# The normalised tokens turned to features by eight 64x64 products instead of two whole-array transposes

## The chip, the cores and the metric

The kernel runs on one core of a Trainium2 chip. The metric is the device time of one execution in microseconds, the median over runs.

## What is computed

64 clips of 375 steps x 16 frequencies go through one block of an audio tower. Each clip gives 45 tokens of 64 features; everything is fp32.

```python
h = layernorm(patches(x) @ W.T + b) * gamma + beta          # 45 tokens of 64 features a clip
h = h + causal_linear_attention(layernorm(h), Q, E)         # 8 heads: Omega = mask * (s Q s'), r = Omega (E s)
n = layernorm(h)
h = h + top2_of_6_experts(n)    # router: relu(n@rw1+rb1)@rw2+rb2, softmax, top 2, softmax of the two
                                # expert: relu(relu(n@w1+b1)@w2+b2)@w3+b3, weighted and summed
```

## The kernel before, in words

Eight clips form one batch (G = 8 batches, k = 0 to 7). A token-major tile holds four pairs of clips: one side of a pair on partitions 0 to 44, the other side on partitions 64 to 108, so ROWS = 109, with T = 45. Feature-major tiles hold 64 features on partitions 0 to 63 for one set of clips and on 64 to 127 for another. Nearly all products are written for 64x64 parts of TensorE's array, so that four of them, one for each part, lie side by side.

Each engine has a program of its own, written out by hand, and the engines meet through semaphores. The loop `for g in range(2, G - 1)` of TensorE mixes three batches in a turn: attention of batch g, the experts of batch k = g - 1, and the gates and last layer of batch k - 1 (and g - 3). The order around the change, in each turn of this loop:

- `qs_products(g, 1)` (L1107), then `last_layer(g - 3, 2)` (L1367), 16 products of 64x64 by 64 columns;
- `h_transposes(k)` (L1220), the changed function: it takes `a_n`, the normalised tokens that VectorE wrote (`normalise_a`, L773), and writes them feature-major into a PSUM bank;
- `omega_products(g, 0)` (L1134), which wait for the copies of `qs` out of PSUM by VectorE (L730) and ScalarE (L492);
- `omega_products(g, 1)`, then `h1_products(k, 0)` (L1277), which wait for `h_feat`, ScalarE's copy of the features (`h_feat_copy`, L514), and so on.

Batch 0 does `h_transposes` ahead of the loop, between `y_products(3)` (L1073) and `r_products(1, 1)` (L1179). Batch 7 does it after the loop, between `gate_spread(6, 1)` (L1336) and `keep_clock(2, om[1])` (L1025), which is two products of the identity with itself that nobody reads; `router_hidden(7)` (L1237) comes next and reads `h_feat`.

PSUM is one tensor of eight banks. `ring` is banks 0 and 1, `om` 2 and 3, `zb` 4 and 5, `ob` 6 and 7. The features of a batch went to `zb[0]`, in the last batch to `ring[0]`. `zb[0]` and `zb[1]` are also the banks of `gate_spread(k, 0)` and `(k, 1)`, whose readers are `weigh(k, 0)` and `weigh(k, 1)` (semaphores `h2_weighted[0]` and `[1]`).

A plain fp32 product shows in the profile as two matmul records and two weight loads, a transpose as one of each.

Of the kernel before, what the change touches and what calls it, by code (L numbers as in the profile page):

```python
# [5 lines left out]
def audio_tower(nc, x, tok_w, tok_b, tok_gamma, tok_beta, attn_q, attn_e, router_w1, router_b1,  # L6
# [9 lines left out]
    T = out.shape[1]  # L16
# [7 lines left out]
    G = CLIPS // GC  # L24
    N = GC * T
    NH = N // 2
    ROWS = 64 + T
# [11 lines left out]
    with ExitStack() as ctx:  # L39
        def sb(name, shape, dt=F32):  # L40
            return ctx.enter_context(nc.sbuf_tensor(name, shape, dt))

        def sem(name):
            return ctx.enter_context(nc.semaphore(name))
# [3 lines left out]
        ident = sb("ident", [128, 128])  # L48
# [70 lines left out]
        a_n = sb("a_n", [128, 2, 2, D])  # L119


        h_feat = sb("h_feat", [128, 2, 2, T])
# [20 lines left out]
        banks = ctx.enter_context(nc.psum_tensor("banks", [128, 8, 512], F32))  # L143
        RING, OM, ZB, OB = 0, 2, 4, 6
        ring = [banks[:, RING + i, :] for i in range(2)]
        om = [banks[:, OM + i, :] for i in range(2)]
        zb = [banks[:, ZB + i, :] for i in range(2)]
# [12 lines left out]
        def clips_of(bank, clips):  # L160
            return bank[:, 0:64 * clips].rearrange("p (c u) -> p c u", u=64)[:, :, 0:T]
# [29 lines left out]
        def gate_columns(part):  # L191
# [35 lines left out]
        r_in_psum, a_ready, a_centred, a_squared, a_var, a_rstd, a_normed, a_in_psum, h_feat_made = (  # L227
            sem(n) for n in ("r_in_psum", "a_ready", "a_centred", "a_squared", "a_var", "a_rstd", "a_normed",
                             "a_in_psum", "h_feat_made"))
# [15 lines left out]
        h2_weighted = [sem(f"h2_weighted{e}") for e in range(EP)]  # L245
# [4 lines left out]
        H2_BANKS = (ring, ob, om)  # L250
        LAST_H2_BANKS = (ring, om, zb)

        def h_bank(k):
            return zb[0] if k < G - 1 else ring[0]

        def gt_bank(k):
            return om[0] if k < G - 3 else ring[1]
# [193 lines left out]
        def _(act):  # L451
            eng = nc.scalar
# [57 lines left out]
            def h_feat_copy(k):  # L510
                act.wait_ge(a_in_psum, k + 1)
                if k:
                    act.wait_ge(h1_in_psum[EP - 1], k)
                eng.copy(h_feat[:].rearrange("p k c t -> p (k c) t"), clips_of(h_bank(k), 4)).then_inc(h_feat_made, 1)  # L514

            def rh_relu(k):
                act.wait_ge(rh_in_psum, k + 1)
# [71 lines left out]
            s_wrap(2)  # L589
            y_square(3)  # L590
            h_feat_copy(0)
            h1_relu(0, 0)
            h1_relu(0, 1)
# [10 lines left out]
            for g in range(2, G - 1):  # L604
                k = g - 1
                qs_copy(g, 1)
                if g == 2:
                    h2_relu(0, 1)
                h_feat_copy(k)
                h1_relu(k, 0)  # L610
                h1_relu(k, 1)
                z_copy(g, 0)
                z_copy(g, 1)
                h_square(g + 1)
                z_copy(g, 2)
                z_copy(g, 3)
                h2_relu(k, 0)
                h2_relu(k, 1)
                probs_exp(k - 1)
                h1_relu(k, 2)  # L620
                rh_relu(k)
                s_wrap(g + 1)
                h2_relu(k, 2)
                if has_output(g):
                    gate_t_copy(k - 1)
                if has_project(g):
                    y_square(g + 2)
                a_square(g)
                s_feat_copy(g + 1)
                if has_tokens(g):  # L630
                    x_copy(g + 3)
                l_exp(k)
                qs_copy(g + 1, 0)


            qs_copy(G - 1, 1)
            h_feat_copy(G - 2)
            h1_relu(G - 2, 0)
            h1_relu(G - 2, 2)
# [380 lines left out]
        def _(pe):  # L1020
            mm, tr = nc.tensor.matmul, nc.tensor.transpose
# [5 lines left out]
            def top(half):  # L1027
                return slice(64 * half, 64 * half + 64)
# [180 lines left out]
            def h_transposes(k):  # L1209
                pe.wait_ge(a_normed, k + 1)  # L1210
                if k == 0:
                    pe.wait_ge(z_copied[0], 2)
                elif k < G - 1:
                    pe.wait_ge(h2_made[2], k)
                if k == G - 1:
                    pe.wait_ge(h2_made[0], k)
                elif k >= 2:
                    pe.wait_ge(h2_weighted[0], k - 1)
                for j in range(2):
                    done = tr(h_bank(k)[:, 128 * j:128 * j + ROWS], a_n[0:ROWS, j, :, :].rearrange("p q d -> p (q d)"),  # L1220
                              ident[0:ROWS, 0:ROWS])
                done.then_inc(a_in_psum, 1)

            def router_hidden(k):
# [151 lines left out]
            for half in range(2):  # L1376
                done = tr(yb[0:128, D * half:D * (half + 1)], tokw_raw[:, BLK * half:BLK * (half + 1)],
                          ident[0:D, 0:D])
# [15 lines left out]
            for i in range(HP):  # L1394
                done = tr(yb[:, D * i:D * (i + 1)], e_raw[:, 128 * i:128 * (i + 1)], ident[0:D, 0:D])
# [26 lines left out]
            r_products(1, 0)  # L1422
            y_products(3)
            h_transposes(0)
            r_products(1, 1)
            pe.wait_ge(rest_loaded, REST_LOADED)
# [12 lines left out]
            for g in range(2, G - 1):  # L1439
                k = g - 1  # L1440
                qs_products(g, 1)
                if g >= 3:
                    last_layer(g - 3, 2)
                h_transposes(k)
                omega_products(g, 0)
                omega_products(g, 1)
# [29 lines left out]
            qs_products(G - 1, 1)  # L1476
            last_layer(G - 4, 2)
            h_transposes(G - 2)
            omega_products(G - 1, 0)
            h1_products(G - 2, 0)  # L1480
# [76 lines left out]
```

## Time and profile before

| | |
|---|---|
| median of 3 runs | 139.57 us (139.51 to 139.82) |
| profiled execution | 138.96 us, of which 137.2 us are the span from first to last instruction |
| TensorE matmul / weight load | 125.3 us (91%) / 103.8 us (76%) |
| VectorE / ScalarE / GpSimd | 96.8 us (71%) / 73.6 us (54%) / 49.0 us (36%) |
| instructions of TensorE | 2934 matmuls and 2934 weight loads of 6986 instructions |
| mean granted TensorE clock | 0.997 of 2.4 GHz |

The busy shares are of the span. A matmul's time runs from its start to a modelled end, so neighbouring matmuls overlap; how fast they follow each other is read from starts.

### The profile page before, as it was taken

The numbers are of one execution on the slowest core, as the hardware profiler recorded it, in microseconds if no ns is written. First come the engines' busy times: TensorE is split into PE (matmuls) and PEld (weight loads), VectorE is DVE, ScalarE is ACT, GpSimd is POOL, SyncE is SP. The second block draws the span as 40 slices with busy tenths as digits, with TensorE's granted clock in tenths as the row PEclk, the third lists the DMA queues.
The fourth block names the chain that finished last, engine by engine and source line by source line (L and its number), as shares of the span: only waits on it lengthen the run. The fifth ranks groups of instructions, "written<-read, shape, count | busy, mean of one in ns | idle before, by whom it ended". The sixth has DMA issues, their size and how long they took to land.

```text
span 137.2 us, 6986 instructions
## 1 busy us (share of the span) xinstructions
PE 125.3 (91%) x2934; PEld 103.8 (76%) x2934; DVE 96.8 (71%) x306; ACT 73.6 (54%) x209; POOL 49.0 (36%) x77
## 2 busy tenths in 40 slices
PE   4979789998988999999979999999998987999990
PEld 4769668767866788878857888788976965887890
DVE  0568387177555889888958796879887888695841
ACT  0322424616585984298427872786289355724720
POOL 7662823904445235423630555055603200020000
PEclk9999999999999999999999999999999999999998
DMA  3553323320000000120003000000100000000111
GB/s 79 123 99 66 30 41 79 65 52 7 0 7 0 5 7 0 34 53 5 5 11 78 5 5 16 18 5 0 25 11 5 2 20 11 5 5 5 32 27 29
DMA packets 12228, 3.67 MB, mean 27 GB/s; under 512 B 9190, under 2 KB 12198, under 8 KB 12198
## 3 DMA queue, kind: packets, MB, share of 16 engines
q1 hardware_dynamic: 12042, 3.15, 11.7%
q8 instruction: 23, 0.38, 1.2%
q10 hardware_dynamic: 156, 0.10, 0.3%
q14 instruction: 7, 0.06, 0.1%
HBM read 2.50 MB, written 0.74 MB: 24 GB/s over the span
## 4 chain that ended last, share of the span: by engine, by line
PE 74%; DVE 10%; issue 7%; ACT 4%; POOL 3%; DVEq 0%; POOLq 0%; ACTq 0%
PE banks L1367 9%; PE banks L1107 8%; PE banks L1134 8%; PE banks L1162 7%; PE banks L1296 6%; PE banks L1192 5%; PE banks L1277 5%; PE banks L1336 5%; PE banks L1073 4%; PE banks L1179 4%; PE banks L1025 4%; POOL st L380 2%; DVE omega L740 2%; PE banks L1357 2%; PE banks L1220 2%
## 5 line engine op out<-in xcount | busy, mean ns | idle before, releaser
L380 POOL TENSOR_TENSOR st<-st,minus_half 109x4 f32<-109x4 f32 x24 | 24.1, 1012 | 62.4 <-DVE st L677 62.4
L532 ACT ACTIVATE h<-banks,b_sb 128x360 f32<-128x360 f32 x24 | 12.6, 559 | 11.7 <-PE banks L1277 10.7
L548 ACT ACTIVATE h<-banks,b_sb 128x180 f32<-128x180 f32 x48 | 16.8, 433 | 1.4 <-PE banks L1296 0.8
L740 DVE TENSOR_TENSOR omega<-banks,causal 109x360 f32<-109x360 f32 x32 | 14.9, 525 | 2.3 <-PE banks L1134 2.3
L501 ACT COPY z_t<-banks 128x360 f32<-128x360 f32 x32 | 13.2, 473 | 5.3 <-PE banks L1162 5.3
L1367 PE MATMUL banks<-w_w,h2w 64*64 64x64 f32 (+1 forms) x768 | 15.1, 219 | 1.1 <-issue 0.9
L1367 PEld LDWEIGHTS banks<-w_w,h2w 64*45 64x45 f32 (+1 forms) x768 | 14.0, 126 | 2.4 <-issue 1.1
L730 DVE COPY qs<-banks 128x360 f32<-128x360 f32 x16 | 8.5, 530 | 8.4 <-PE banks L1107 8.2
L492 ACT COPY qs<-banks 128x360 f32<-128x360 f32 x16 | 7.4, 464 | 12.7 <-PE banks L1107 12.4
L1107 PE MATMUL banks<-s_feat,q_w 64*64 64x180 f32 x256 | 13.0, 318 | 1.0 <-issue 0.5
L1134 PE MATMUL banks<-qs,s_feat 64*64 64x180 f32 (+1 forms) x256 | 12.7, 320 | 1.1 <-DVE omega L740 0.8
L1162 PE MATMUL banks<-omega,s 45*64 45x180 f32 x256 | 13.1, 323 | 0.1
L852 DVE TENSOR_TENSOR h2w<-banks,h 128x360 f32<-128x360 f32 x24 | 11.4, 524 | 1.8 <-PE banks L1336 1.8
L1296 PE MATMUL banks<-h,w_w 64*64 64x180 f32 x192 | 11.0, 320 | 1.4 <-ACT h L532 1.4
L1073 PE MATMUL banks<-tokw_t,x_t 128*64 128x64 f32 (+1 forms) x256 | 10.5, 244 | 0.9 <-ACT x_t L463 0.9
L1134 PEld LDWEIGHTS banks<-qs,s_feat 64*64 64x64 f32 (+1 forms) x256 | 8.7, 125 | 3.2 <-DVE omega L740 1.1
L1073 PEld LDWEIGHTS banks<-tokw_t,x_t 128*64 128x64 f32 (+1 forms) x256 | 9.7, 149 | 1.7 <-ACT x_t L463 1.0
L1162 PEld LDWEIGHTS banks<-omega,s 45*64 45x64 f32 x256 | 8.7, 132 | 2.9 <-issue 1.5
L1277 PE MATMUL banks<-h_feat,w_w 64*64 64x180 f32 x192 | 10.8, 318 | 0.0
L1025 PE MATMUL banks<-ident 128*128 128x128 f32 x46 | 9.2, 350 | 1.7 <-POOL ident L364 1.7
L1107 PEld LDWEIGHTS banks<-s_feat,q_w 64*64 64x64 f32 x256 | 8.9, 132 | 1.9 <-issue 0.9
L1025 PEld LDWEIGHTS banks<-ident 128*128 128x128 f32 x46 | 7.6, 246 | 2.7 <-POOL ident L364 1.7
(121 smaller groups left out, 229.6 us busy)
## 6 DMA issues: line engine op xcount, KB each, us to landing
xin<-in_x_dram SPq DMA_DIRECT2D x16, 64.0 KB
out_dram<-hbuf SPq DMA_DIRECT2D x16, 45.0 KB, 1.8
w_w<-in_L_ffn_expert_w_dram SPq DMA_DIRECT2D x5, 96.0 KB, 2.5
xin<-in_x_dram SPq DMA_DIRECT2D x15, 28.0 KB
q_w<-in_L_attn_Q_dram SPq DMA_DIRECT2D x2, 128.0 KB, 2.9
e_raw<-in_L_attn_E_dram SPq DMA_DIRECT2D x1, 128.0 KB, 2.8
b_raw<-in_L_ffn_expert_b_dram SPq DMA_DIRECT2D x8, 1.5 KB
tokw_raw<-in_L_tok_W_dram ACTq DMA_DIRECT2D x1, 64.0 KB, 2.3
```

The lines of the kernel that those rows point to most:

```text
L380: eng.tensor_tensor(st[0:ROWS, 1, :], st[0:ROWS, 0, :], minus_half[0:ROWS, :], ALU.pow).then_inc(done, 1)
L501: eng.copy(z_t[:].rearrange("p h (u k c) t -> p u c k h t", u=2, c=2)[:, u, side], z_bank(k, u, side)[:, 0:N].rearrange("p (k h t) -> p k ...
L548: done = eng.activation(h2[k % 2][:, 2 * e + side, :], h2_bank(k, e, side), ACT.Relu, bias=b2_sb[:, 2 * e + side:2 * e + side + 1])
L740: eng.tensor_tensor(omega[0:ROWS, u, :, j].rearrange("p c h t -> p c (h t)"), banks[0:ROWS, om_first(k, u):om_first(k, u) + 2, NH * j:NH * ...
L1025: mm(bank[:, 0:128], ident[:], ident[:], start=True, stop=True)
L1073: done = mm(tb[clip_rows(side), D * p:D * (p + 1)], x_t[:, p, first:first + WIDTH[side]], tokw_t[:, chunk, :], start=chunk == 0, stop=chun ...
L1107: done = mm(QS_BANKS[u][half][top(par), NH * i:NH * (i + 1)], q_w[top(half), 2 * u + i, 64 * par:64 * par + 64], s_feat[top(half), clips, ...
L1134: done = mm(banks[clip_rows(side), om_first(k, u) + par, NH * j:NH * (j + 1)], s_feat[top(par), slot, 0:WIDTH[side]], qs[top(par), 2 * p + ...
L1162: done = mm(z_bank(k, u, side)[top(par), NH * j:NH * (j + 1)], s[k % 2][rows, 2 * u + j, :], omega[rows, u, par, j].rearrange("p h t -> p ...
L1277: done = mm(banks[top(par), h1_bank(k, e) + half, layer_cols(k, e)], w1_w[top(half), e, 64 * par:64 * par + 64], h_feat[top(half)].rearran ...
L1296: done = mm(h2_bank(k, e, side)[top(half)], w2_w[top(side), e, :], h1[top(side), e, half, :], start=True, stop=True)
L1367: done = mm(ob[half][clip_rows(side), D * j:D * (j + 1)], h2w[top(half), expert, 2 * j + side, 0:WIDTH[side]], w3_w[top(half), expert, :], ...
```

## The change

Each of the two transposes took a 109x128 tile (two clip pairs) and wrote 128 partitions x 109 columns of one bank, with the identity of 109 rows. Now each side of a pair (45 rows) and each 64-feature half is a plain product of its own with a 45x45 part of the identity: 2 (j) x 2 (side) x 2 (q) = eight products. Side 0 writes the first bank of a pair, side 1 the second; the pair is `zb[0]`, `zb[1]`, and for the last batch `ring[0]`, `ring[1]`. ScalarE's copy reads the same 180 columns from two banks instead of from one. In batches 2 to 6 TensorE also waits for `h2_weighted[1]`.

```diff
-        def h_bank(k):
-            return zb[0] if k < G - 1 else ring[0]
+        def h_first(k):
+            return ZB if k < G - 1 else RING
...
-                eng.copy(h_feat[:].rearrange("p k c t -> p (k c) t"), clips_of(h_bank(k), 4)).then_inc(h_feat_made, 1)
+                eng.copy(h_feat[:], banks[:, h_first(k):h_first(k) + 2, 0:128].rearrange(
+                    "p c (k u) -> p k c u", k=2)[:, :, :, 0:T]).then_inc(h_feat_made, 1)
...
+                if 2 <= k < G - 1:
+                    pe.wait_ge(h2_weighted[1], k - 1)
                 for j in range(2):
-                    done = tr(h_bank(k)[:, 128 * j:128 * j + ROWS], a_n[0:ROWS, j, :, :].rearrange("p q d -> p (q d)"),
-                              ident[0:ROWS, 0:ROWS])
+                    for side in range(2):
+                        rows = slice(64 * side, 64 * side + T)
+                        for q in range(2):
+                            done = mm(banks[top(q), h_first(k) + side, 64 * j:64 * j + T], a_n[rows, j, q, :],
+                                      ident[rows, rows], start=True, stop=True)
                 done.then_inc(a_in_psum, 1)
```

## Rows read from the trace of the kernel before

**Rows 1.** The page's head: span, busy time (share) xinstructions, granted clock in 40 slices.

```profile
span 137.2 us, 6986 instructions
PE 125.3 (91%) x2934; PEld 103.8 (76%) x2934; DVE 96.8 (71%) x306; ACT 73.6 (54%) x209; POOL 49.0 (36%) x77
PEclk9999999999999999999999999999999999999998
```

**Rows 2.** The page's chain of work that ended last, shares by engine.

```profile
PE 74%; DVE 10%; issue 7%; ACT 4%; POOL 3%; DVEq 0%; POOLq 0%; ACTq 0%
```

**Rows 3.** Groups by form: line, operation, out<-in, shape, count | busy us, mean ns.

```profile
L1220 PE MATMUL banks<-ident,a_n 109*128 109x109 f32 x16 | 3.3, 285 | 0.3 <-DVE a_n L773 0.3
...
L1367 PE MATMUL banks<-w_w,h2w 64*45 64x64 f32 x384 | 14.3, 217 | 0.9 <-issue 0.9
```

**Rows 4.** Timeline around batch 6: start us, us, engine, line, operation, count.

```profile
109.82 0.65 PE L1367 MATMUL banks<-w_w,h2w 64*45 64x64 f32 x32
...
110.09 0.53 DVE L730 COPY qs<-banks 128x360 f32<-128x360 f32 x1 [0.77 <-PE banks L1107]
...
110.40 0.41 PE L1220 MATMUL banks<-ident,a_n 109*128 109x109 f32 x2
...
110.74 0.52 PE L1134 MATMUL banks<-qs,s_feat 64*64 64x180 f32 x8
...
110.85 0.31 ACT L514 COPY h_feat<-banks 128x180 f32<-128x180 f32 x1 [0.29 <-PE banks L1220]
```

**Rows 5.** Timeline around batch 1; the bracket is idle time before, and its releaser.

```profile
41.50 0.53 DVE L730 COPY qs<-banks 128x360 f32<-128x360 f32 x1 [0.36 <-PE banks L1107]
...
42.14 0.67 PE L1134 MATMUL banks<-qs,s_feat 64*64 64x180 f32 x12 [0.37 <-DVE qs L730]
```

**Rows 6.** Timeline of batches 2, 4 and 5: VectorE's copy, then the product after it.

```profile
55.38 0.53 DVE L730 COPY qs<-banks 128x360 f32<-128x360 f32 x1 [0.25 <-PE banks L1107]
...
56.03 0.83 PE L1134 MATMUL banks<-qs,s_feat 64*64 64x180 f32 x16
...
83.47 0.53 DVE L730 COPY qs<-banks 128x360 f32<-128x360 f32 x1 [0.48 <-PE banks L1107]
...
84.15 1.69 PE L1134 MATMUL banks<-qs,s_feat 64*64 64x180 f32 x29
...
97.07 0.53 DVE L730 COPY qs<-banks 128x360 f32<-128x360 f32 x1 [0.25 <-PE banks L1107]
...
97.73 0.52 PE L1134 MATMUL banks<-qs,s_feat 64*64 64x180 f32 x8
```

**Rows 7.** Timeline around batch 0, TensorE.

```profile
34.21 0.41 PE L1220 MATMUL banks<-ident,a_n 109*128 109x109 f32 x2 [0.32 <-DVE a_n L773]
34.54 0.85 PE L1179 MATMUL banks<-e_t,z_t 128*64 128x65 f32 x22
```

**Rows 8.** Timeline around batch 7, TensorE.

```profile
123.01 0.47 PE L1336 MATMUL banks<-gate_t,spread 64*128 64x184 f32 x2
...
123.41 0.41 PE L1220 MATMUL banks<-ident,a_n 109*128 109x109 f32 x2
...
123.65 0.63 PE L1025 MATMUL banks<-ident 128*128 128x128 f32 x4
...
124.22 0.38 PE L1237 MATMUL banks<-h_feat,rw_diag 128*64 128x90 f32 x4
```

**Rows 9.** Timeline around batch 3 and after batch 4: two stops without a wait.

```profile
68.51 0.54 PE L1367 MATMUL banks<-w_w,h2w 64*64 64x64 f32 x21
69.99 0.42 PE L1367 MATMUL banks<-w_w,h2w 64*45 64x64 f32 x11 [0.94 <-issue]
...
84.57 0.93 PEld L1134 LDWEIGHTS banks<-qs,s_feat 64*64 64x64 f32 x26 [0.23 <-issue]
```

**Rows 10.** The page's DMA queues: packets, MB, share of 16 engines.

```profile
q8 instruction: 23, 0.38, 1.2%
```

**Rows 11.** Windows: stretch, us, then busy (xcount) by engine, clock, DMA share, GB/s.

```profile
69.98:84.56 14.58, 14.31 (x369) 11.96 (x369) 11.73 (x37) 9.26 (x27) 5.70 (x7) 1.00 0.11 23
```

## The prediction, made before the changed kernel ran

> **What bounds the kernel now.** I read the page first. TensorE is busy 91% of the span at a full clock (2.4 GHz level) from the first slice to the next to last, so its clock is no part of the question [rows 1]. The chain of work that ended last runs through TensorE for 74% of the span [rows 2]. A TensorE step made shorter may therefore shorten the whole, but only where TensorE, and not a copy that it waits for, decides when the next step starts. So I then read the timeline around every one of the eight places where the changed function runs, always with one question: what released the instruction behind it?
>
> **What the old step takes.** In batch 6 the last-layer records begin at 109.82, the group lasts 0.65 us and one record 0.217, so the last of the 32 starts at 109.82 + 0.65 - 0.217 = 110.25; that is 31 steps in 0.43 us, 14 ns a record [rows 3, 4]. The first transpose starts only at 110.40, and the omega products behind the second one at 110.74 [rows 4]. So from the last 64x64 product before to the first after there pass 0.49 us, of which 0.15 us lie ahead of the first transpose, where the records before followed at 14 ns: leaving the 64x64 parts for the whole array costs a pause.
>
> **What the new step takes.** Eight plain products are 16 records of 45 columns. The trace has no such product; the nearest is the last layer's, 64 columns in 64x64 parts at 14 ns a record. That gives 16 x 14 = 0.22 us; by columns alone it would be 45/64 of it, 0.16 us; from above I bound it by the old step itself, which has two records in 0.34 us (110.40 to 110.74): 0.34 us. I take 0.22, because the shape, parts and kind of product are those of the last layer. No pause stands before or after it, where the neighbours are in 64x64 parts too. Omega could then start 0.24 us after the last 64x64 record instead of 0.49: TensorE is given back 0.25 us in each of batches 1 to 6, 1.5 us together, if nothing else holds omega.
>
> The Trainium skill speaks against the 14 ns: "TensorE: Matmul & The Clock Gate", Part 1, says that the distance between the starts of two matmuls never goes below about 25 ns however few the columns. By it the sixteen records would take 0.40 us, an estimate, and the step would be about as long as before. This trace has 14 ns, because the records are spread over four parts of the array, and the measurement decides.
>
> **What holds omega.** In batch 1 TensorE stood idle until VectorE's copy of qs was there: the copy ends at 41.50 + 0.53 = 42.03, omega starts at 42.14, so 0.11 us lie between the end of a copy and the product that it releases [rows 5]. Now the same sum where omega did not show a wait. Batch 6: copy ends at 110.62, earliest omega 110.73, actual 110.74: 0.01 to be had of 0.25 [rows 4]. Batch 2: 55.91, 56.02, actual 56.03: 0.01. Batch 4: 84.00, 84.11, actual 84.15: 0.04. Batch 5: 97.60, 97.71, actual 97.73: 0.02 [rows 6]. Batch 1: nothing. The transposes fill the time in which the copy runs; that cover is nearly exactly as long as what it covers. What is late next is the copy, which starts when the qs products end, and the change doesn't touch these. The six batches but batch 3 thus give 0.08 us together.
>
> **Batch 3** is another case. There TensorE stopped in the middle of the last layer, after 21 of 32 records, for 0.94 us, with no wait of the program [rows 9]. The copy had long ended. Here the whole 0.25 us is to be had (I take 0.23).
>
> **The two ends.** Batch 0: the transposes start when a_n is there (34.21), the 128x64 products follow at 34.54 [rows 7]. New: 34.21 + 0.22, then a pause for leaving the 64x64 parts, of 0.15 as above: 34.58, so 0.04 later. Batch 7: the transposes stand between two forms that use the whole width, and behind them two products that only keep the clock, in the transposes' own mode: 123.41 to 123.65, 0.24 us [rows 8]. New: 0.22 and the pause of 0.15, 0.37: 0.13 later for the clock-keeping products and so for the router's first product, which starts at 124.22 straight behind them. The features themselves come no later: last record at 123.41 + 0.21, plus 0.22 to its end, 123.84, against the old end of 123.82. From both sides: with 0.16 and 0.34 us for the step, batch 0 gives -0.02 to +0.16 and batch 7 +0.07 to +0.25.
>
> **The small parts.** The wait for `h2_weighted[1]` is free: `qs_products(g, 1)`, two steps ahead of it on the same engine, has waited for `h2_weighted[2]` of the same batch, which VectorE writes later than `[1]`. Behind it in TensorE's queue stand the eight products and omega. ScalarE's copy reads two banks instead of one. The old one takes 0.31 us [rows 4]; from below I take no change, from above one more copy of that kind, 0.31 us. In the loop its reader, `h1_products(k, 0)`, stands behind at least 16 omega records, which hide it; without that cover, and in batch 7, the 0.31 would be on the path. I take nothing.
>
> Direct sum: +0.04 - 0.08 - 0.23 + 0.13 = -0.14 us.
>
> **The instruction stream.** The change has a second effect, and I think it the larger. The two stops without a wait [rows 9] lie a definite way apart. TensorE's instructions are fetched in packets: q8 moved 23 packets with 0.38 MB [rows 10]; TensorE executed 2934 + 2934 instructions [rows 1] plus some 200 for semaphores, about 6070, or some 260 a packet. Between the two stops lie 369 matmuls and 369 weight loads, 738 [rows 11], and by my count of the waits in the program about 30 semaphore instructions: 768, three packets of 256. So I read the stops as ends of a block reached before the next one was there, in the stretch where instructions are shortest (qs, three parts of the last layer, transposes, omega). Other block ends cost nothing.
>
> The Trainium skill, "Runtime: NRT & Kernel Launch", section on instruction fetch mechanics, has blocks of 16 KiB or 256 instructions, and says that the cost of crossing one is mostly hidden. The size agrees with this trace's packets and with the distance of the stops; the 0.94 us disagrees with the second part, and the measurement decides. By that rule nothing would come of moving blocks, and the direct sum would stand alone (rival 1).
>
> The change adds 28 records in each batch (32 for 4), 224 in all, and about one packet. Block ends move to earlier work: by batch 3 three steps, 84 instructions, lie ahead. The block end that stopped the last layer of that turn then falls before the second qs products, some 1.1 us earlier in the work, and the one in batch 4's omega 112 or more earlier. The two old stops, 0.94 + 0.21 = 1.15 us, go away where they are. What the moved ends cost where they land is not in this trace: from below nothing, from above two stops like the larger, 1.9 us. I count four block ends after the change that follow the one before closely (under about 4 us), as there were before, but three of them fall among 180-column products, which take longer per instruction. I take 0.8 us. Net -0.35 us.
>
> **Sum.** -0.14 - 0.35 = -0.5 us. The profiled execution took 138.96 us, 137.2 of it span and 1.76 around it, and lies 0.6 under the median of the runs; carried over to the median: 139.57 - 0.5 = 139.1 us. What can be told from no change here is 0.2%, 0.28 us.
>
> **Rivals.**
>
> 1. *The copies and the two ends take it all, and the stops come back as large.* -0.14 and nothing else: 139.4. For it: stop-sized pauses must occur somewhere if dense stretches stay dense. Chance 0.27, for all that ends within 0.28 us. (The rule of hidden fetches in the Trainium skill, "Runtime: NRT & Kernel Launch", would lead here.)
> 2. *More stops (the other side).* The stream is longer by 224 instructions, the new ones being among the shortest. If two block ends meet the last layers or the new products before their block is there, each costs 0.94: -0.14 - 1.15 + 1.9 = +0.6 us, 140.2. It decides once the stops without a wait sum to over 1.6 us (1.15 + 0.14 + 0.28). Against it: two stops in 23 ends before. Chance 0.14.
> 3. *The small products follow slowly.* At the upper bound, 0.34 us a step (21 ns a record), omega is still held by the copy (110.25 + 0.36 = 110.61, under 110.73), but batch 0 loses 0.16 and batch 7 0.25, and batch 3 gains 0.13 in place of 0.23: with 0.08 from the others +0.2, the stops as before: 139.8. A copy from two banks that costs 0.31 more in batch 7 makes it 140.1. Chance 0.09. (By the Trainium skill's 25 ns, "TensorE: Matmul & The Clock Gate", Part 1, each end would lose 0.06 more, an estimate.)
> 4. *TensorE's time counts whole.* If my 0.11 us of release is too long and the copies let omega go, six times 0.25 come: -1.5 + 0.17 = -1.3, with -0.35 for the stops 137.9. Against it: four batches show the same 0.11 to 0.15. Chance 0.05.
>
> The forecast has 0.45, with a range of its own of 138.3 to 139.3 (0 to 1.1 us for the moved stops, rounded). Faster by over 0.2%: 0.45 + 0.05 = 0.50; within: 0.27; slower: 0.14 + 0.09 = 0.23. The range for 8 in 10 is 138.2 to 140.1, from both ends of the moved stops.
>
> **What would show it.** Right: in batches 1 to 6 the new records begin within 0.03 us of the last layer's, 16 in about 0.22 us, and then TensorE idles before omega with VectorE's copy as releaser, 0.2 us or so each; no stop of 0.94 us in the last layer at batch 3; other stops without a wait summing to under 1 us; clock-keeping products some 0.37 us behind the step's start in batch 7. Wrong: a pause ahead of the new products; 25 ns between records; omega earlier than 0.1 us after the copy's end; stops in the same places as before, which would refute the blocks.

## The result, and the profile after

The changed kernel takes 138.56 us (median of 10 runs, 137.87 to 138.83); the kernel before took 139.54 us beside it (10 runs). The ratio is 0.9936, with a 95% interval of 0.9914 to 0.9958: faster by 0.64%, some 0.9 us. Forecast were 139.1 us and faster, with 138.3 to 139.3 as the forecast's own range. The profiled execution took 138.57 us; the one of before took 138.96, so that the two traces differ by 0.4 us of the 0.9, and what is read from them must be read in single steps, not in ends. All times and ratios below are over undisturbed executions, while the profiles of the kernels with 192 added instructions ahead of six clock-keeping products (one old, one changed) and of the first with 64 are of disturbed, longer ones, so that they serve to show where stops lie, and their entries in the second table of the experiments are rough.

The page of the changed kernel: head, busy time, instruction queue, chain by engine (answering [rows 1, 2, 10]).

```profile
span 136.8 us, 7215 instructions
PE 124.5 (91%) x3046; PEld 104.6 (76%) x3046; DVE 96.8 (71%) x306; ACT 73.5 (54%) x209; POOL 49.0 (36%) x77
...
q8 instruction: 24, 0.39, 1.3%
...
PE 75%; DVE 10%; issue 7%; ACT 4%; POOL 3%; DVEq 0%; POOLq 0%; ACTq 0%
```

TensorE has 112 matmuls and 112 weight loads more (16 records for 2 in eight batches), 24 instruction packets for 23, and less busy time by 0.8 us.

The new step in batch 2: timeline, all engines (start us, us, engine, line). L1373 is the last layer, L731 VectorE's copy of qs, L1226 the new products, L1135 omega.

```profile
55.11 0.67 PE L1373 MATMUL banks<-w_w,h2w 64*45 64x64 f32 x32
...
55.39 0.53 DVE L731 COPY qs<-banks 128x360 f32<-128x360 f32 x1 [0.24 <-PE banks L1108]
...
55.59 0.44 PE L1226 MATMUL banks<-ident,a_n 45*64 45x45 f32 x16
...
56.03 0.37 PE L1135 MATMUL banks<-qs,s_feat 64*64 64x180 f32 x4
56.08 0.31 ACT L514 COPY h_feat<-banks 128x180 f32<-128x180 f32 x1 [0.23 <-PE banks L1226]
```

The group of the new products, by form: count | busy us, mean ns | idle time before.

```profile
L1226 PE MATMUL banks<-ident,a_n 45*64 45x45 f32 x128 | 3.7, 229 | 0.3 <-DVE a_n L774 0.3
```

Sixteen records last from 55.59 to a last start of 55.59 + 0.44 - 0.23 = 55.80: 15 steps of 14 ns. The last layer's last record starts at 55.11 + 0.67 - 0.22 = 55.56, and the new ones follow 0.03 us later, where the transposes came 0.15 later. And then TensorE, ready at about 55.82, starts omega at 56.03, exactly where the old kernel did [rows 6]: the copy ends at 55.92, and 0.11 us pass. The profile names no idle time there, since a record's modelled end (55.80 + 0.23) covers the gap; it is read from the starts.

Where the time was won and given back shows in the starts of the omega products. A batch is counted here by the step ahead of them, as in the rows: the omega products behind the step of batch k are themselves those of batch k + 1. Batches 3 to 5 of the changed kernel:

```profile
69.39 1.44 PE L1135 MATMUL banks<-qs,s_feat 64*64 64x180 f32 x32
...
82.91 1.44 PE L1135 MATMUL banks<-qs,s_feat 64*64 64x180 f32 x32
...
97.19 1.44 PE L1135 MATMUL banks<-qs,s_feat 64*64 64x180 f32 x32
```

| omega behind the step of batch | 2 | 3 | 4 | 5 | 6 | router of batch 7 | last matmul |
|---|---|---|---|---|---|---|---|
| before, us | 56.03 | 70.68 | 84.15 | 97.73 | 110.74 | 124.22 | 133.89 |
| changed, us | 56.03 | 69.39 | 82.91 | 97.19 | 110.07 | 123.68 | 133.35 |
| difference | 0 | -1.29 | -1.24 | -0.54 | -0.67 | -0.54 | -0.54 |

The whole lead comes in one turn, that of the 0.94 us stop, and 0.7 of it is given back in the turn to batch 5. The stops without a wait in the changed kernel are these (two gaps of 0.26 us marked "issue" at the first qs products of a turn, before 66.31 and 79.67 us, stand in both kernels, end 0.1 us after ScalarE's copy of `x_t`, for which these products wait, and are not meant):

```profile
85.18 0.82 PEld L1163 LDWEIGHTS banks<-omega,s 45*64 45x64 f32 x24 [0.25 <-issue]
```

```profile
90.37 0.34 PE L1206 MATMUL banks<-eye,fold 64*45 64x65 f32 x9 [0.19 <-issue]
...
95.90 0.62 PE L1108 MATMUL banks<-s_feat,q_w 64*64 64x180 f32 x9 [0.59 <-issue]
```

The two of [rows 9] are gone; three others have come, the largest in the qs products of the turn to batch 5.

Idle time understates a stop, since it is counted from the modelled end of the record before. From start to start the old stop in the last layer lasted 1.16 us (68.83 to 69.99), where the records around it follow at 14 ns.

The two ends. Batch 0, TensorE, changed kernel, and under it the line of the kernel before that was not shown ahead:

```profile
34.21 0.45 PE L1226 MATMUL banks<-ident,a_n 45*64 45x45 f32 x16 [0.32 <-DVE a_n L774]
34.59 1.15 PE L1180 MATMUL banks<-e_t,z_t 128*64 128x65 f32 x32
35.70 1.15 PE L1283 MATMUL banks<-h_feat,w_w 64*64 64x180 f32 x24
```

```profile
35.69 1.15 PE L1277 MATMUL banks<-h_feat,w_w 64*64 64x180 f32 x24
```

The next products come 0.05 us later than in [rows 7], but one step on, at the first expert layer, the two kernels are 0.01 apart, since that layer waits for ScalarE's copy of the features, which ends at 35.60 us in the one and 35.59 in the other. Batch 7, TensorE, changed kernel:

```profile
122.66 0.45 PE L1226 MATMUL banks<-ident,a_n 45*64 45x45 f32 x16
123.04 0.71 PE L1026 MATMUL banks<-ident 128*128 128x128 f32 x4
123.68 0.38 PE L1243 MATMUL banks<-h_feat,rw_diag 128*64 128x90 f32 x4
```

From the step's start the clock-keeping products come after 0.38 us and the router after 1.02; it was 0.24 and 0.81 [rows 8]. The new form is 0.21 us dearer there.

### The profile page after: what moved, and what is told of

Same layout as the page of the kernel before. It is cut to its first block, busy times and chain, and to the rows that moved or that the text cites. A ratio compares the mean times of both kernels' runs of the same rounds, so it can differ in the third digit from the quotient of the medians.

```text
span 136.8 us, 7215 instructions
## 1 busy us (share of the span) xinstructions
PE 124.5 (91%) x3046; PEld 104.6 (76%) x3046; DVE 96.8 (71%) x306; ACT 73.5 (54%) x209; POOL 49.0 (36%) x77
## 4 chain that ended last, share of the span: by engine, by line
PE 75%; DVE 10%; issue 7%; ACT 4%; POOL 3%; DVEq 0%; POOLq 0%; ACTq 0%
PE banks L1373 9%; PE banks L1108 8%; PE banks L1135 8%; PE banks L1163 7%; PE banks L1302 6%; PE banks L1193 5%; PE banks L1283 5%; PE banks L1342 5%; PE banks L1074 4%; PE banks L1180 4%; PE banks L1026 4%; POOL st L380 2%; DVE omega L741 2%; PE banks L1363 2%; PE banks L1087 2%
## 5 line engine op out<-in xcount | busy, mean ns | idle before, releaser
L731 DVE COPY qs<-banks 128x360 f32<-128x360 f32 x16 | 8.5, 531 | 9.6 <-PE banks L1108 9.4
L1373 PE MATMUL banks<-w_w,h2w 64*45 64x64 f32 (+1 forms) x768 | 14.8, 218 | 0.1
L1373 PEld LDWEIGHTS banks<-w_w,h2w 64*64 64x64 f32 (+1 forms) x768 | 14.0, 126 | 1.1 <-DVE h2w L853 0.7
L1135 PE MATMUL banks<-qs,s_feat 64*64 64x180 f32 (+1 forms) x256 | 12.0, 319 | 1.2 <-DVE omega L741 0.7
L1135 PEld LDWEIGHTS banks<-qs,s_feat 64*64 64x64 f32 (+1 forms) x256 | 8.7, 125 | 2.4 <-issue 1.2
```

Of the source, the lines that this page charges most:

```text
L1135: done = mm(banks[clip_rows(side), om_first(k, u) + par, NH * j:NH * (j + 1)], s_feat[top(par), slot, 0:WIDTH[side]], qs[top(par), 2 * p + ...
L1373: done = mm(ob[half][clip_rows(side), D * j:D * (j + 1)], h2w[top(half), expert, 2 * j + side, 0:WIDTH[side]], w3_w[top(half), expert, :], ...
```

## The experiments

All ratios are to runs of the kernel before on the same chip, with their 95% intervals.

**Does the copy hold omega?** The old kernel with almost nothing in the step's place in batches 2 to 6 (their features are left out), and as many instructions as before.

```diff
                 for j in range(2):
+                    if 2 <= k < G - 1:
+                        continue
                     done = tr(h_bank(k)[:, 128 * j:128 * j + ROWS], a_n[0:ROWS, j, :, :].rearrange("p q d -> p (q d)"),
                               ident[0:ROWS, 0:ROWS])
+                if 2 <= k < G - 1:
+                    done = mm(h_bank(k)[top(0), 0:16], a_n[0:T, 0, 0, :], ident[0:T, 0:16], start=True, stop=True)
```

> The kernel before, in which batches 2 to 6 leave out both transposes and in their place make one product of 16 columns in a 64x64 part (two matmul records and two weight loads, as many instructions as before, so that the instruction blocks end where they did). The features of these batches are thus not computed: the step costs nearly nothing. Theory (the copy of qs holds the omega products): omega still starts 0.11 us after the copy's end in batches 2, 4, 5 and 6, and only batch 3, where the copy has long ended, gains, some 0.45 us; total -0.4 to -0.6 us. Rival (TensorE's own time counts): 0.45 us in each of five batches, -2.2 us. Under both the stop of 0.94 us after 21 records of the last layer stays where it is.

Measured: 138.94 us, ratio 0.9992 (0.9951 to 1.0034): no change. The timeline around batch 2 of this kernel, TensorE:

```profile
55.62 0.24 PE L1225 MATMUL banks<-ident,a_n 45*64 45x16 f32 x2
...
56.03 0.37 PE L1134 MATMUL banks<-qs,s_feat 64*64 64x180 f32 x4 [0.18 <-DVE qs L730]
```

TensorE now idles 0.18 us and the profile names VectorE's copy; omega starts at 56.03 for the third time, with the step at 0.34, 0.22 and nearly 0 us. The rival's -2.2 us is refuted. A gain in batch 3 is there (omega at 70.10 for 70.68), but 0.3 us of it is a shorter stop and 0.3, not 0.45, the step; and the total is nearer to nothing than the expected -0.4 to -0.6. In the profiled execution the stop in the last layer stayed in its place, behind the same 21st record (of the eleven after it the line below has ten, the other stands in a line of its own), and a new one came at another of the block ends, in the qs products of batch 6's turn:

```profile
69.71 0.37 PE L1371 MATMUL banks<-w_w,h2w 64*45 64x64 f32 x10 [0.67 <-issue]
...
109.53 0.38 PE L1107 MATMUL banks<-s_feat,q_w 64*64 64x180 f32 x4 [0.47 <-issue]
```

It takes 0.6 us back, just what batch 3 gave.

**Do the stops belong to block ends, and what do they cost?** The same old kernel, with instructions added where TensorE waits, ahead of all eight batches' loop work. First form:

```diff
             y_products(1)
-            keep_clock(6, om[0])
+            keep_clock(4, om[0])    # 3 for 128, 2 for 192
+            small(18)               # 35 for 128, 52 for 192: 64x64 parts, 16 columns
```

> The kernel before, the same work, with 64 instructions more ahead of s_transposes(0), in time in which TensorE waits or only keeps its clock (two clock-keeping products fewer, 18 small products in their place). Theory (blocks of 256 instructions): both stops leave their places; stops without a wait are found 64 instructions earlier in the stream or not at all. The end that fell in batch 4's omega falls in the last layer ahead of it and may cost up to 0.9 us there; total time differs from before by -1.0 to +1.0 us. Rival (the stops have nothing to do with blocks, or fetches are hidden): the stop of 0.94 us stays after 21 records of the last layer of batch 3's turn, and the time is the same within 0.2 us.

> The same with 128 instructions more (three clock-keeping products fewer, 35 small ones). Theory: block ends 128 instructions earlier than before; by the layout this is nearest to where the changed kernel has them in batches 4 and 5 (112 and 140 instructions); no 0.94 us stop in the last layer of batch 3's turn; time -0.9 to +0.5 us. Rival: the time and stops as before.

> The same with 192 instructions more (four clock-keeping products fewer, 52 small ones). Theory: block ends 192 instructions earlier, which is 64 later than before with one block more; stops elsewhere than before, time -0.9 to +1.0 us. Over the four placements of before (0, 64, 128, 192) theory has a spread of 0.5 us or more between best and worst; rival under 0.2 us.

Measured: 140.38, 141.08 and 140.59 us, ratios 1.0104 (1.0059 to 1.0149), 1.0118 (1.0048 to 1.0187), 1.0117 (1.0067 to 1.0166). All are slower, which by itself says nothing of blocks, for the edit had a cost of its own that I had not foreseen. Where the stops moved is as expected in the one with 64 more: the stop of the omega products behind batch 4's step now lies in the last layer ahead of them, with 0.81 us. The qs products of batch 0 in the same kernel, and that stop:

```profile
16.51 2.68 PE L1113 MATMUL banks<-s_feat,q_w 64*64 64x180 f32 x32
...
87.00 0.64 PE L1373 MATMUL banks<-w_w,h2w 64*45 64x64 f32 x26 [0.81 <-issue]
```

The qs products took 2.68 us instead of 1.46, and by the omega products of batch 0 the three kernels were 2.65 to 3.41 us late (21.01, 21.34, 21.77 against 18.36). With 128 and 192 more the last matmul was only 2.1 and 1.8 us later than in the kernel before: behind that point they had won 0.9 and 1.7 us, with the old transposes; the one with 192 more has no stop at a block end of over 0.2 us. The comparison was muddled, and I made it again with all six clock-keeping products in place.

```diff
             y_products(1)
             keep_clock(6, om[0])
+            small(16)               # 32 for 128, 48 for 192: 32x32 parts, 8 columns, 4 instructions each
```

> The kernel before with 64 instructions more ahead of s_transposes(0): all six clock-keeping products stay, and 16 products of 8 columns in 32x32 parts fill the 1.0 us in which TensorE waits at 13.5 us. So unlike the three kernels with fewer clock-keeping products, the qs products of batch 0 should keep their 1.46 us (2.7 us at the lower clock level). Theory: the same work, so the time differs from before by where block ends fall alone; in the kernel with 64 more and the lower clock they fell in the last layer of two turns, with stops of 1.0, 0.8, 0.3 us; hence +0.3 to +1.0 us against before. Rival (block ends don't matter): 0 within 0.2 us.

> The same with 128 instructions more (32 small products). Theory: one larger stop of about 0.8 us in place of 1.2 and 0.2: -0.3 to -0.9 us against before, up to 0.2 us of it lost again if the small products last past the wait. Rival: 0 within 0.2 us.

> The same with 192 instructions more (48 small products). Theory: no stop in a last layer at all: -0.8 to -1.6 us against before, so at least as fast as the changed kernel, with the old transposes. Up to 0.4 us may be lost at the small products. Rival: 0 to +0.4 us.

Measured: 141.31 us, ratio 1.0145 (1.0086 to 1.0203); 138.80 us, 0.9945 (0.9906 to 0.9985); and 138.26 us, 0.9906 (0.9866 to 0.9947). The same computation in the same order spans 2.4% by the number of idle instructions ahead of it. Theory's three directions hold; 64 cost 2.0 us, more than its +1.0. Stops with 64 more, TensorE:

```profile
83.98 0.64 PE L1373 MATMUL banks<-w_w,h2w 64*45 64x64 f32 x26 [0.80 <-issue]
...
98.22 0.25 PE L1373 MATMUL banks<-w_w,h2w 64*45 64x64 f32 x1 [0.39 <-issue]
```

With 128 more the longest left is this one, a weight load in the qs products, where a stop of about 0.8 us was expected:

```profile
95.75 0.13 PEld L1113 LDWEIGHTS banks<-s_feat,q_w 64*64 64x64 f32 x1 [0.47 <-issue]
```

With 192 more they are in omega and, against what was expected, in one last layer:

```profile
57.35 1.28 PE L1140 MATMUL banks<-qs,s_feat 64*64 64x180 f32 x28 [0.28 <-issue]
...
110.34 0.33 PE L1373 MATMUL banks<-w_w,h2w 64*64 64x64 f32 x7 [0.47 <-issue]
```

**Is the new form faster whatever the block ends?** The same additions in the changed kernel.

> The changed kernel with 64 instructions more ahead of s_transposes(0), the same 16 small products as in the old kernel's run with 64. Question: is the changed form faster whatever the block ends, or only where they happened to fall? Theory A (only the stops differ; the form itself is worth 0.1 to 0.2 us): over the four placements 0, 64, 128, 192 the changed kernel averages within 0.4 us of the old kernel's average, and single placements of it differ by 1 us or more, so at least one of the three is slower than 139.3 us. Theory B (the form itself gives the 0.9 us): all three lie about 0.9 us under the old kernel's with the same number.

> The same with 128 instructions more. Theory A: anywhere between 137.7 and 140.5; by the layout the block ends of batches 3 to 5 lie 212 to 268 instructions ahead of the old kernel's, which is about where the old kernel's own lie with none (256), so about 139 to 139.6 us and a stop in the last layer again. Theory B: about 137.9 us (the old kernel's 138.8 less 0.9).

> The same with 192 instructions more; the block ends of batches 3 to 5 lie 276 to 332 ahead, which is 20 to 76 counted in the next block, near the old kernel's run with 64, its slowest. Theory A: slowest of the four, 139.5 to 141 us (0.3 to 0.65 of it at the small products). Theory B: about 138.2 us.

Measured: 138.74 us, ratio 0.9959 (0.9925 to 0.9993); 140.62 us, 1.0084 (1.0045 to 1.0123); 143.05 us, 1.0222 (1.0134 to 1.0310).

| instructions added | 0 | 64 | 128 | 192 | mean |
|---|---|---|---|---|---|
| old transposes, ratio | 1 | 1.0145 | 0.9945 | 0.9906 | 0.9999 |
| new products, ratio | 0.9936 | 0.9959 | 1.0084 | 1.0222 | 1.0050 |
| old, omega of batch 0 to last matmul, us | 115.5 | 116.0 | 114.4 | 115.0 | 115.2 |
| new, the same | 115.0 | 114.8 | 116.9 | 117.0 | 115.9 |

The lower rows are from the profiles, from the first omega product to the start of the last matmul; they leave out what the added products cost at the start, which is 3.4 us in the last one. Theory B, that the form itself gives 0.9 us, is refuted: at two of four placements the new form is the slower one, by 1.4% (1.0084 / 0.9945) and 3.2%, of which last the slow start is a part (the first omega products come 2.7 us later than in the old kernel with the same addition, by the profiles). Of theory A the main part holds: the placements of one form differ by more than 1 us, and two of the new ones are over 139.3 us. Its sizes were off. The means were to lie within 0.4 us of each other, and the new form's is 0.7 us higher, in the lower rows too, which leave the slow start out; so these runs show no gain of the form itself. With 128 I expected 139 to 139.6 us, with 192 at most 141.

The kernel with 128 more shows best what a block end is. TensorE around the new step in batches 2, 3 and 4:

```profile
55.77 0.32 PE L1232 MATMUL banks<-ident,a_n 45*64 45x45 f32 x8
57.01 0.33 PE L1232 MATMUL banks<-ident,a_n 45*64 45x45 f32 x8 [0.91 <-issue]
```

```profile
70.18 0.39 PE L1232 MATMUL banks<-ident,a_n 45*64 45x45 f32 x10
71.48 0.32 PE L1232 MATMUL banks<-ident,a_n 45*64 45x45 f32 x6 [0.92 <-issue]
```

```profile
84.64 0.43 PE L1232 MATMUL banks<-ident,a_n 45*64 45x45 f32 x12
85.67 0.32 PE L1232 MATMUL banks<-ident,a_n 45*64 45x45 f32 x4 [0.61 <-issue]
```

And the window between two of these stops (us, busy and count by engine):

```profile
56.99:71.47 14.48, 13.30 (x370) 11.65 (x370) 11.67 (x37) 8.95 (x26) 5.69 (x7) 1.00 0.11 23
```

The stop cuts the sixteen records after 8, then 10, then 12: two records and their two weight loads later each turn. So these turns of the new kernel have four instructions less than the distance of the stops. With 370 + 370 records and 28 semaphore instructions in the trace, that distance is 768 = 3 x 256, and a turn has 764. The same turns of the old kernel have 29 less, 735, so its block ends wander by 33 instructions a turn; the new kernel's come back to nearly the same product, until in the last turns the transposes of x fall away and the turns get shorter. A bad place is then bad three times. With 192 more it is the last layer:

```profile
59.34 0.55 PE L1379 MATMUL banks<-w_w,h2w 64*64 64x64 f32 x22 [0.36 <-issue]
```

```profile
73.56 0.50 PE L1379 MATMUL banks<-w_w,h2w 64*64 64x64 f32 x19 [0.75 <-issue]
```

```profile
88.35 0.48 PE L1379 MATMUL banks<-w_w,h2w 64*45 64x64 f32 x18 [1.31 <-issue]
```

The Trainium skill, "Runtime: NRT & Kernel Launch", on instruction fetch mechanics, has instructions fetched in blocks of 256 while the engine works through the ones before, mostly hidden. This case agrees with the 256 and not with the last words: the stops shown here stand, counted over the whole of TensorE's instructions, at multiples of 256 from each other in every kernel, with 0.2 to 1.3 us each. They even stand at the same numbers in all fourteen: behind the first 193 + 256 n instructions of TensorE that the trace has.

The traces also hold each packet of the queue q8 by itself, and they tell what a stop is: the packet of the block came late. There are 34 block ends behind the first at which over 0.2 us pass from one start on TensorE to the next. At all of them TensorE goes on 1.20 to 1.57 us after the landing of the latest packet (2.27 to 2.94 us after its start). And of all 323 block ends behind the first, with a stop or without, none is passed sooner than 1.20 us after the block's packet, packets and blocks counted in order. Four cases, in us:

| block begins behind instruction | packet starts | lands | block begins | idle before |
|---|---|---|---|---|
| 2753, kernel before (batch 3) | 67.40 | 68.48 | 69.99 | 0.94 |
| 2753, changed kernel | 63.77 | 64.85 | 67.77 | none |
| 2753, changed kernel with batch 7 in the old form | 65.83 | 66.78 | 68.20 | 0.19 |
| 4289, changed kernel (turn to batch 5) | 93.57 | 94.52 | 95.90 | 0.59 |

The second and third have the same instructions up to there and began the block before at the same time (62.97 and 62.96 us), but the packet started 0.80 us after that in one and 2.87 us in the other. The stop of the third, TensorE:

```profile
68.20 0.27 PE L1380 MATMUL banks<-w_w,h2w 64*64 64x64 f32 x3 [0.19 <-issue]
```

**Is the new form dearer in batch 7?** The changed kernel, batch 7 alone in the old form.

```diff
                 for j in range(2):
+                    if k == G - 1:
+                        done = tr(ring[0][:, 128 * j:128 * j + ROWS], a_n[0:ROWS, j, :, :].rearrange("p q d -> p (q d)"),
+                                  ident[0:ROWS, 0:ROWS])
+                        continue
                     for side in range(2):
```

(and `h_feat_copy` reads `ring[0]` for this batch, as it did.)

> The changed kernel with batch 7 alone back in the old form (two transposes, one bank); block ends are the same up to batch 7 and 28 instructions later in the two blocks behind it. Theory: the step to the router's first product takes 0.81 us again instead of 1.02, so -0.2 us against the changed kernel, about -1.1 against before. Rival (the small products are no dearer at the end, the router is held by the copy of the features either way): equal to the changed kernel.

Measured: 138.36 us, ratio 0.9950 (0.9902 to 0.9998), by the runs not to be told from the changed kernel's 0.9936. The step in the trace:

```profile
122.47 0.41 PE L1227 MATMUL banks<-ident,a_n 109*128 109x109 f32 x2
122.72 0.63 PE L1029 MATMUL banks<-ident 128*128 128x128 f32 x4
123.28 0.38 PE L1250 MATMUL banks<-h_feat,rw_diag 128*64 128x90 f32 x4
```

0.25 and 0.81 us, as in the kernel before. The 0.21 us of the step are shown. That they reach the end is not shown by the times, but by the traces: from the router's first product to the last matmul it is 9.67 us in all three kernels.

**A version better than both.** The last edit and eight small products (32 instructions), which put the recurring block ends between two fast placements.

> The changed kernel with batch 7 in the old form and 32 instructions more ahead of s_transposes(0) (8 small products), between the two placements of block ends that were fast (0 and 64). Theory: block ends that come back in each turn fall 32 instructions earlier than in the changed kernel, among 180-column products, and the one of 0.9 us in the qs products moves to the group ahead of it; batch 7 takes 0.2 us less; together 137.9 to 138.5 us, 0.7 to 1.1% under the kernel before. If block ends between two fast placements can be slow, 138.5 to 139.3.

Measured: 137.66 us (6 runs, 137.45 to 138.09), ratio 0.9878 (0.9833 to 0.9923): faster than the kernel before by 1.2%, and under the changed kernel's 0.9936, if with intervals that touch. It beat the lower end of what was expected. Its one stop without a wait of over 0.3 us that matmuls show:

```profile
90.13 0.32 PE L1083 MATMUL banks<-tokw_t,x_t 128*64 128x64 f32 x4 [0.34 <-issue]
```

From omega of batch 0 to the last matmul it takes 114.15 us, less than all other kernels here but one: the old transposes with 192 instructions more and two clock-keeping products take 113.87, also without the new form.

## Why the prediction was right, and where it was off

*What holds omega.* Right. The copy of qs holds it in batches 1 to 6 of the changed kernel, where omega starts 0.10 to 0.11 us after the copy's end, and in the kernel with next to nothing in the step in all of these but batch 3. The 0.25 us that TensorE gets back in a turn is there and buys nothing.

*The new step.* Right: 14 ns a record, 0.22 us, no pause ahead of it. That a pause stands where the form changes is what the Trainium skill, "TensorEngine Tiling (Array Packing)", Key Properties, calls the drain on a mode switch; here 0.15 us.

*Batch 0 and the small parts.* +0.05 at the next product against a forecast of +0.04, then absorbed before the expert layer. The copy from two banks took what the copy from one took, 0.31 us. The added wait did not show as idle time.

*Batch 7.* The sign was right and the size was off: the step and its pause cost 0.14 more (0.13 forecast), but the clock-keeping products then lasted 0.64 us to the router's first product instead of 0.57. I had taken their length as given. The term is 0.21. The features do come later, by 0.07: ScalarE's copy of them begins 0.51 us after the step's start, for 0.44, and still ends 0.19 before the router.

*Batch 3 and the stops.* The stop after 21 records of the last layer was read as the end of an instruction block, and it went away when the end moved. That is where the gain came from; the placement runs and the packets show it. The sizes were off, and offset each other. First, batch 3's own 0.23 us could not be had beside the end of the stop: once the stop is gone, the copy of qs (to 69.29 us) holds omega there as well (69.39). From omega to omega that turn takes 13.36 us in the changed kernel and 13.40 in the old one with 128 idle instructions and six clock-keeping products, which has no stop in it. So the step was worth 0.04 of the 1.29 us there, and the stop the rest. Second, block ends cost more than the idle time at them. Between the omega products behind steps 2 and 6 lie 54.71 us in the kernel before, 54.04 in the changed one, and 53.07 in the old one with 192 more and two clock-keeping products, which has no stop. By that the old ends cost 1.6 us in place of 1.15, and the moved ones some 1.1 in place of 0.8 (estimates, with 0.1 us for the step itself in these batches). So the profiled pair meets the forecast's -0.5 us, but with block ends at -0.5 for -0.35, and the direct sum at about nothing for -0.14. The medians of the runs have some 0.4 us more, and where they won it is not shown: the kernel before was profiled in an execution 0.6 us under its median, and one pair can't settle that.

*The reason for that term* was wrong in part. I held block ends among 180-column products to be nearly free, and those that follow the one before closely to be the dear ones. In the changed kernel 0.59 us were lost among such products (qs of the turn to batch 5), 5.5 us behind the block end before, and 0.47 in another. What decides is when the packet starts, against when TensorE comes to the end. What starts it was not isolated: over all the traces it comes between 1.0 us before and 3.4 us after the first instruction of the block before, and it stays open why it comes late in one execution or kernel and early in the next. That a change moves time by this way is shown; how much an execution loses cannot be told from the stream of instructions alone.

*The rival of more stops* had 0.14, and is what the very same edit does at other placements: +0.8% with 128 idle instructions ahead, more with 192. The forecast should have said that its sign hung on a number that the change does not control.

## What to carry to other kernels

Before a change to TensorE's step is counted as a gain, look at what releases the next step: a copy out of PSUM that ends 0.1 us earlier hides all of it. In a stream of short TensorE instructions, look for idle time that the profile puts down to "issue" in the middle of a group, and count instructions between such stops; if they are multiples of 256 apart, any edit that adds instructions moves them, and the packets of the instruction queue show whether one came late. Then test an edit at several placements (some idle instructions ahead) and compare means, and place the block ends on purpose at the end.

## What the runs showed that I had not expected

Small products ahead of the first attention products can cost more than their own time. In four of the ten kernels with them the qs products of batch 0 ran at about half the pace: the three with fewer clock-keeping products, and one with all six. These are the lines of the old kernel with 192 more, and of the changed one with the same addition:

```profile
16.57 1.46 PE L1113 MATMUL banks<-s_feat,q_w 64*64 64x180 f32 x32
```

```profile
17.23 2.68 PE L1114 MATMUL banks<-s_feat,q_w 64*64 64x180 f32 x32
```

The distance of the starts is that of the lower clock level (1.2 of 2.4 GHz). The views give the clock as 1.00 in that stretch, but only because the trace has no record of the clock there. Its first record, of the full clock, begins at 21.43 to 22.06 us in these four and at 12.52 to 15.22 us in nine others (one kernel has none). In the kernel before it begins at 13.56: its clock-keeping products follow at 0.21 us up to 13.54 and the last one after 0.12. So the prediction's full clock "from the first slice" was read from a row that says nothing of its first tenth; no term hung on it. TensorE had been busy with clock-keeping and small products up to 15.2 us in both kernels shown, and they have the same instructions up to there; why the clock rose at 14.45 us in one and at 22.06 in the other is not shown. The row of the clock alone would not have shown the loss; the distance of the starts does.
